# A macaron block on eight cores: another order of the first loads, three rotating PSUM banks, and another order of routing and attention

## The chip, the cores and the metric

One Trainium2 chip, 8 cores. Each core runs the same program on one sequence of 512 tokens; no data passes between cores. The metric is the device time in microseconds (us) of the slowest of the 8 cores, the median of several runs. The cores read their own copies of the weights.

## The reference, cut to what matters

```python
x = x + 0.5 * ffn(layernorm(x))        # first feed-forward  (FFN1)
x = x + attention(layernorm(x))        # second-order Taylor linear attention, 8 heads of 16
x = x + 0.5 * ffn(layernorm(x))        # second feed-forward (FFN2), the same weights

def ffn(x):                            # D, H, O, E, TOPK = 128, 512, 128, 8, 2
    logits = x @ gate_w.T + gate_b
    probs = softmax(logits)
    vals, idx = top_k(probs, 2)
    dense_gate = zeros((N, E)).at[arange(N)[:, None], idx].set(vals)
    h = relu(einsum('nd,edh->neh', x, w1) + b1)
    y = einsum('neh,eho->neo', h, w2) + b2      # every expert, for every token
    return einsum('ne,neo->no', dense_gate, y)

def attention(x):
    q, k, v = rms_norm(x) projected; q, k -> [1, x, x*x^T / sqrt 2]
    out = (q @ (k^T v)) / max(q @ sum(k), eps)
    return out @ w_out
```

All is in float32; the kernel splits each factor into a high and a low part of type fp32r and takes three products (high by high, high by low, low by high).

## The kernel before, in words

**Units.** A feed-forward is a list of blocks (expert, and which half of the 512 tokens, or both), `ORDER`, 13 in each feed-forward. A block is cut into units of work: 32 units in each feed-forward. TensorE's loop `ffn` runs over u = 0 to 34. In step u it does `mm1(u)` (first layer of unit u into a PSUM bank z), then `misc(f, u)` (everything else that has been given a place in the list, by hand), then `mm2(u - 3)` (second layer of the unit three steps back, into a bank y). A bank z goes round over three banks in FFN1; in FFN2 over two for the first eight units. ScalarE's `round_h` takes relu(z) to hh, VectorE's `split_h` (L1115) takes the low part hl, and both feed `mm2`. Each engine has such a loop with hand-written places (`u == 5` and the like), and every engine works strictly in its list's order: an instruction that waits holds up all behind it. A feed-forward's step takes TensorE about 1.4 us where nothing waits.

**y banks.** `Y_BANK` gives the second layer's bank: 0, 1, 2 for the first three blocks, then 0 and 1 in turn; bank 2 is N. `gate_y` (L1137, VectorE) adds b2 and multiplies by the gate's row, and frees the bank.

**Start.** The SP queue issues x's first half (L425), the biases (L426), the first expert's w1 (`load_part(0)`, L402), x's second half (L428), small tables, then the other weights. VectorE takes the statistics of the first half, waits for the second half, takes its statistics, and only then normalises both (`normed`, L1168), since its list has that order. TensorE fills waits with idle matmuls (`keep_busy`, L1067) at some places.

**Weights in FFN1.** `project_weights(e)` (L890) puts an expert's w1 less its last row into a PSUM bank (`projected`: Q for experts 0, 2, 3 and 4, y's bank 1 for 1, M for 5 to 7), ScalarE rounds it (`round_part`, L631), VectorE takes the low part (`split_part`, L1239), and that frees the bank. The steps are `PROJECT_UNIT`, `HI_UNIT` and, for the parts that GpSimd splits, `POOL_LO`.

**Routing.** `logits` (L860), then on VectorE `shift_logits`, `first_expert`, `second_expert` and `gate_values` (L1186 to L1233): small operations, each waiting for the one before. `transpose_gates` turns the gates' table by two sets of matmuls: the plain float32 gates (L868) and the split ones (L870). ScalarE copies both (`copy_gT`, first the plain one). The plain ones go to memory and come back as rows over all partitions (the SP queue's `gate_rows`). For six blocks (`SELECTED`) there is no time for that: `gate_row` (L903) makes the row with a matmul in bank Q, and ScalarE's `copy_row` (L623) takes it into the ring of rows. `LATE_ROWS` and `row_unit` give their steps.

**Around FFN2.** The attention's second half of tokens is done inside FFN2's first steps: `heads_den(1)`, `heads_out(1)`, VectorE's `invert_den`, `divide(1)` (L1287), `project(1)`, `add_attention(1)` (L1251), `statistics` (L1143 to L1159), `normed`, `transpose_xn(LN2 + 1)` (L838), `split_xT`. In VectorE's list the routing of the first half (`shift_logits(1)` to `gate_values(1)`) stands in steps 1 and 2, before `divide(1)` in step 4 and `add_attention(1)` in step 5. The transposes of FFN2's second half stand in TensorE's step 7, those of the gates in steps 3 and 12.

Of the kernel before, what the change touches and what calls it, by code (L numbers as in the profile page):

```python
# [36 lines left out]
P = 128  # L37
NB, T, D = 8, 512, 128
TC = T // P
# [49 lines left out]
Y_BANK = [(0, 1, 2)[q] if q < 3 else (q + 1) % 2 for q in range(len(ORDER))]  # L89
# [27 lines left out]
LATE_ROWS = {0: 7, 1: 8, FIRST_OF[FFN2]: 4, FIRST_OF[FFN2] + 4: 13}  # L117
SELECTED = (0, 1, FIRST_OF[FFN2], FIRST_OF[FFN2] + 1, FIRST_OF[FFN2] + 4, FIRST_OF[FFN2] + 5)
# [3 lines left out]
def row_unit(q):  # L122

    return LATE_ROWS.get(q, last_unit(q) + LAG - 1)


def selected_before(q):

    return sum(p < q for p in SELECTED)


def gate_unit(q):

    return max(LATE_ROWS.get(q, 0) + 1, last_unit(q) + LAG + 1)
# [49 lines left out]
def macaron(nc, x_d, gamma_d, wq_d, wkv_d, wo_d, gw_d, gb_d, w1_d, b1_d, w2_d, b2_d, out_d):  # L184
    with ExitStack() as ctx:
# [6 lines left out]
        def sem(name):  # L192
# [38 lines left out]
        lg, lg2, ex, first, second, gates = (  # L231
            sb(n, [P, TC, E]) for n in ("lg", "lg2", "ex", "first", "second", "gates"))
        red, total, rcp = sb("red", [P, TC]), sb("total", [P, TC]), sb("rcp", [P, TC])
        gates_hl = sb("gates_hl", [P, TC, 2, E], F32R)
        gTs = sb("gTs", [2 * E, T], F32R)
        gTp = sb("gTp", [QUAD + E, T])
        gates_dr = nc.dram_tensor("gates_dr", (E, T), F32, kind="Internal").ap()
# [76 lines left out]
        pick_ready, row_full, row_ready = sem("pick_ready"), sem("row_full"), sem("row_ready")  # L314
        gT_plain, gates_stored = sem("gT_plain"), [sem(f"gates_stored{r}") for r in range(len(ROUTES))]
# [47 lines left out]
        def projected(e):  # L363
            return y[:, 1, :] if e == 1 else Q_bank if e < 5 else M[:, :]
# [30 lines left out]
        def _(sp):  # L395
# [3 lines left out]
            def load_part(n):  # L399
                w, e = parts[n]  # L400
# [26 lines left out]
            load_part(0)  # L427
# [26 lines left out]
        def _(pool):  # L454
# [30 lines left out]
            pool.memset(b1_col[:, :, :], 0.0).then_inc(b1_col_zeroed, 1)  # L485
            pool.wait_ge(ident_ready, 1)
# [54 lines left out]
            def ffn(f):  # L541
                for u in range(UNITS + LAG + 2):
# [12 lines left out]
                    elif u == 6:  # L555
# [21 lines left out]
        def _(act):  # L577
# [22 lines left out]
            def round_xT(o):  # L600
                act.wait_ge(xT_full, o + 1)
                hi = nTh if LN_ATTN <= o < LN2 else xTh
                src = N if o == LN1 + 1 else M
# [6 lines left out]
            def copy_gT(r):  # L610
                act.wait_ge(gT_full, r + 1)
                c = route_chunks(r)
                if r > 0:
                    act.wait_ge(gates_stored[r - 1], 16)
                act.activation(gTp[QUAD:QUAD + E, c.start * P:c.stop * P], M[QUAD:QUAD + E, 0:(c.stop - c.start) * P],
                               ACT.Copy).then_inc(gT_plain, 1)
                act.activation(gTs[:, c.start * P:c.stop * P], M[0:2 * E, 0:(c.stop - c.start) * P], ACT.Copy).then_inc(gT_ready, 1)

            def copy_row(q):

                act.wait_ge(row_full, selected_before(q) + 1)
                need(act, gy_done, q - ROW_RING + 1)
                act.activation(gate[:, q % ROW_RING, 0:width(q)], Q_bank[:, 0:width(q)], ACT.Copy).then_inc(row_ready, 1)  # L623
# [66 lines left out]
            def ffn(f):  # L690
                for u in range(UNITS + LAG + 1):
# [6 lines left out]
                    for q in range(len(ORDER)):  # L698
                        if ffn_of(q) == f and row_unit(q) == u and q in SELECTED:
                            copy_row(q)  # L700
                    if f == FFN1:
                        if u == 3:
                            exps(0)
                        if u == 6:
# [7 lines left out]
                        if u == 30:  # L712
                            round_xT(LN_ATTN)
                        if u in (32, 33):
                            copy_kv(0, u - 32)
                            place_kv(u - 32)
                    else:
                        if u == 0:
                            exps(1)
                        if u == 3:  # L720
                            copy_gT(1)
                        if u == 7:
                            round_xT(LN2 + 1)
                        if u == 9:
                            exps(2)
                        if u == 12:
                            copy_gT(2)

            first_bias()
# [27 lines left out]
        def _(pe):  # L757
# [30 lines left out]
            def mm2(v):  # L788
# [5 lines left out]
                if k == 0:  # L794
                    need(pe, gy_done, last_in(Y_BANK, q) + 1)
                    if q == 1:
                        pe.wait_ge(w_lo[2], 1)
# [6 lines left out]
            def transpose_sum(i):  # L804
# [7 lines left out]
                elif i == NH:  # L812
                    pe.wait_ge(gT_ready, len(ROUTES))
# [17 lines left out]
            def transpose_xn(o):  # L831
# [3 lines left out]
                out = N if o == LN1 + 1 else M  # L835
# [16 lines left out]
            def logits(r):  # L852
                f, c0, c1 = ROUTES[r]
                pe.wait_ge(gw_split, 2)
                xT_ready((LN1, LN2)[f] + (c1 - 1) // HC)
# [8 lines left out]
            def transpose_gates(r):  # L864
                pe.wait_ge(gates_ready, r + 1)
                c0, c1 = ROUTES[r][1:]
                for c in range(c0, c1):
                    pe.matmul(M[QUAD:QUAD + E, (c - c0) * P:(c - c0 + 1) * P], gates[:, c, :], ident[:, :], start=True, stop=True)  # L868
                for c in range(c0, c1):
                    mm = pe.transpose(M[0:2 * E, (c - c0) * P:(c - c0 + 1) * P],  # L870
                                      gates_hl[:, c, :, :].rearrange("p n e -> p (n e)").bitcast(F32), ident[:, :])
                mm.then_inc(gT_full, 1)

            def project_weights(e):
# [8 lines left out]
                elif e == 2:  # L883
                    pe.wait_ge(w_lo[0], 1)
                elif e == 5:
                    pe.wait_ge(gT_ready, 1)
                elif e != 1:
# [566 lines left out]
```

## Time and profile before

| | |
|---|---|
| median of 3 runs | 163.81 us (163.61 to 164.62) |
| the profiled execution's own time | 163.91 us |
| its span, slowest core (core 4) | 162.2 us |
| spans of the others | 157.3 to 159.1 us |
| busy: PE, DVE, ACT, POOL | 144.9, 99.2, 70.6, 47.9 us |
| mean DMA rate | 53 GB/s; 4.2 MB of weights come between 5 and 24 us |

A row of the timeline reads: start in us, length in us, engine, line of the kernel, operation, output<-inputs, shapes, count; the bracket tells how long the engine sat idle before it and what released it. PE is TensorE, DVE VectorE, ACT ScalarE, POOL GpSimd, SPq the SP queue. The granted clock is a share of TensorE's full 2.4 GHz; 0.50 is the lower level, 1.2 GHz.

### The profile page before, as it was taken

The numbers are of one execution on the slowest core, as the hardware profiler recorded it, in microseconds if no ns is written. First come the engines' busy times: TensorE is split into PE (matmuls) and PEld (weight loads), VectorE is DVE, ScalarE is ACT, GpSimd is POOL, SyncE is SP. The second block draws the span as 40 slices with busy tenths as digits, with TensorE's granted clock in tenths as the row PEclk, the third lists the DMA queues.
The fourth block names the chain that finished last, engine by engine and source line by source line (L and its number), as shares of the span: only waits on it lengthen the run. The fifth ranks groups of instructions, "written<-read, shape, count | busy, mean of one in ns | idle before, by whom it ended". The sixth has DMA issues, their size and how long they took to land.

```text
span 162.2 us, 2895 instructions; the slowest of 8 cores (157.3 to 162.2 us)
## 1 busy us (share of the span) xinstructions
PE 144.9 (89%) x1053; PEld 121.1 (75%) x1053; DVE 99.2 (61%) x252; ACT 70.6 (44%) x143; POOL 47.9 (30%) x73
## 2 busy tenths in 40 slices
PE   7649978499999999979896999999896899999993
PEld 7448764367787899979884679768895698878992
DVE  1494784313658677695478473896779447566452
ACT  3035743535766457433572426334342444444410
POOL 3263633003173576531673001000311011131130
PEclk9996999957999999999999999999999999999999
DMA  1699860132011012101000000001000123200201
GB/s 50 155 270 268 231 211 0 40 83 74 0 34 32 4 32 67 43 32 27 0 0 4 0 4 0 6 1 58 8 4 0 19 68 110 69 27 5 32 0 65
DMA packets 10131, 8.65 MB, mean 53 GB/s; under 512 B 1462, under 2 KB 8318, under 8 KB 10118
## 3 DMA queue, kind: packets, MB, share of 16 engines
q1 hardware_dynamic: 10034, 8.45, 19.5%
q8 instruction: 8, 0.13, 0.3%
q14 instruction: 5, 0.04, 0.1%
q10 hardware_dynamic: 84, 0.03, 0.1%
HBM read 8.16 MB, written 0.29 MB: 52 GB/s over the span
## 4 chain that ended last, share of the span: by engine, by line
PE 72%; DVE 15%; ACT 4%; issue 3%; DMA 3%; SPq 1%; POOL 0%; DVEq 0%; ACTq 0%
PE y L759 7%; PE y L760 7%; PE y L761 7%; PE z L780 6%; PE z L785 6%; PE z L781 6%; DVE hl L1115 3%; DMA x<-in_x 3%; PE DEN L785 2%; PE DEN L780 2%; PE DEN L781 2%; ACT hh L581 2%; PE z L759 2%; DVE xn L1168 2%; PE M L890 2%
## 5 line engine op out<-in xcount | busy, mean ns | idle before, releaser
L1115 DVE SCALAR_TENSOR_TENSOR hl<-z,hh 128x512 fp32r<-128x512 f32 x46 | 31.6, 689 | 28.7 <-ACT hh L581 28.3
L581 ACT ACTIVATE hh<-z 128x512 fp32r<-128x512 f32 x46 | 27.4, 597 | 37.2 <-PE z L785 37.1
L759 PE MATMUL y<-hh,w2h 128*128 128x256 f32 (+1 forms) x100 | 32.7, 327 | 0.0
L511 POOL TENSOR_TENSOR acc<-acc,gy 128x256 f32<-128x256 f32 (+1 forms) x18 | 16.7, 927 | 48.1 <-DVE gy L1137 48.1
L760 PE MATMUL y<-hl,w2h 128*128 128x256 f32 (+1 forms) x100 | 30.2, 302 | 0.0
L761 PE MATMUL y<-hh,w2l 128*128 128x256 f32 (+1 forms) x100 | 30.1, 301 | 0.0
L780 PE MATMUL z<-xTh,w1h 128*128 128x256 f32 (+1 forms) x76 | 23.2, 322 | 0.0
L781 PE MATMUL z<-xTh,w1l 128*128 128x256 f32 (+1 forms) x76 | 22.5, 313 | 0.0
L759 PEld LDWEIGHTS y<-hh,w2h 128*128 128x128 f32 x100 | 18.8, 188 | 2.0 <-issue 0.9
L760 PEld LDWEIGHTS y<-hl,w2h 128*128 128x128 f32 x100 | 18.9, 189 | 1.7 <-issue 0.9
L761 PEld LDWEIGHTS y<-hh,w2l 128*128 128x128 f32 x100 | 18.8, 188 | 0.9
L1115 DVE SCALAR_TENSOR_TENSOR hl<-DEN,hh 128x512 fp32r<-128x512 f32 x18 | 12.4, 690 | 10.6 <-ACT hh L581 10.4
L785 PE MATMUL z<-xTl,w1h 128*128 128x256 f32 (+1 forms) x76 | 18.8, 313 | 0.0
L503 POOL TENSOR_TENSOR w2l<-stage,w2h 128x512 fp32r<-128x512 f32 x8 | 10.3, 1283 | 22.4 <-ACT w2h L631 22.4
L581 ACT ACTIVATE hh<-DEN 128x512 fp32r<-128x512 f32 x18 | 10.8, 598 | 13.6 <-PE DEN L785 13.4
L780 PEld LDWEIGHTS z<-xTh,w1h 128*128 128x128 f32 x76 | 15.0, 197 | 1.4 <-issue 0.6
L781 PEld LDWEIGHTS z<-xTh,w1l 128*128 128x128 f32 x76 | 15.0, 198 | 0.8
L457 POOL TENSOR_TENSOR rstd<-var,mhalf 128x2 f32<-128x2 f32 x6 | 4.2, 705 | 36.0 <-DVE var L1159 31.6
L785 PEld LDWEIGHTS z<-xTl,w1h 128*128 128x128 f32 x76 | 12.8, 198 | 0.8
L1137 DVE SCALAR_TENSOR_TENSOR gy<-y,b2c,gate 128x256 f32<-128x256 f32 (+1 forms) x21 | 11.4, 542 | 3.0 <-PE y L761 2.8
L780 PE MATMUL DEN<-xTh,w1h 128*128 128x256 f32 (+1 forms) x28 | 8.9, 334 | 0.0
L781 PE MATMUL DEN<-xTh,w1l 128*128 128x256 f32 (+1 forms) x28 | 8.5, 320 | 0.0
(212 smaller groups left out, 250.0 us busy)
## 6 DMA issues: line engine op xcount, KB each, us to landing
stage<-in_w SPq DMA_DIRECT2D x16, 256.0 KB, 6.9
gate<-gates_dr SPq DMA_DIRECT2D x14, 128.0 KB, 2.9
gate<-gates_dr SPq DMA_DIRECT2D x6, 256.0 KB, 3.2
x<-in_x SPq DMA_DIRECT2D x2, 128.0 KB, 3.6
out<-x SPq DMA_DIRECT2D x2, 128.0 KB, 1.7
phq<-in_wkv SPq DMA_DIRECT2D x1, 128.0 KB, 4.7
phq<-in_wq SPq DMA_DIRECT2D x1, 64.0 KB, 5.0
wo<-in_wo SPq DMA_DIRECT2D x1, 64.0 KB, 4.7
```

The source lines that it names most:

```text
L457: pool.tensor_tensor(rstd[:, chunks(o % NH)], var[:, chunks(o % NH)], mhalf[:, :], ALU.pow).then_inc(rstd_ready, 1)
L503: pool.tensor_tensor(part_lo[n][rows], stage[rows, n, :], part_hi[n][rows].bitcast(F32), ALU.subtract).then_inc(w_lo[n], 1)
L511: pool.tensor_tensor(acc[:, tokens(q)], acc[:, tokens(q)], gy[:, q % 2, 0:width(q)], ALU.add).then_inc(acc_done, 1)
L581: act.activation(hh[:, v % RING, :], z_of(v), ACT.Relu).then_inc(h_hi, 1)
L759: pe.matmul(out, a_hi, b_hi, start=start, stop=False)
L760: pe.matmul(out, a_hi, b_lo, start=False, stop=False)
L761: return pe.matmul(out, a_lo, b_hi, start=False, stop=stop)
L780: pe.matmul(out[:, cc * w:(cc + 1) * w], w1h[:, e, col], x_hi, start=(cc == 0), stop=False)
L781: pe.matmul(out[:, cc * w:(cc + 1) * w], w1l[:, e, col], x_hi, start=False, stop=False)
L785: mm = pe.matmul(out[:, cc * w:(cc + 1) * w], w1h[:, e, col], x_lo, start=False, stop=(cc == len(cols) - 1))
L1115: dve.scalar_tensor_tensor(hl[:, v % RING, :], z_of(v), 0.0, hh[:, v % RING, :].bitcast(F32), ALU.max, ALU.subtract).then_inc(h_lo, 1)
L1137: dve.scalar_tensor_tensor(out, y_of(q), b2c[:, e:e + 1], gate[:, q % ROW_RING, 0:width(q)], ALU.add, ALU.mult).then_inc(gy_done, 1)
```

## The change

The diff does eight things. In the last two functions below, VectorE's, the lines shown are those of FFN2.

1. x's second half is issued in third place of the SP queue; the first expert's w1 (`load_part(0)`) moves to ScalarE's queue, ahead of ScalarE's first work.
2. Two idle matmuls are put before each of the first two `transpose_xn`.
3. `Y_BANK` goes over three banks in each feed-forward. Where the attention uses bank N, two waits are added (`gy_done` before `sum_keys`, `on_ready` before FFN2's third block).
4. `projected` goes over Q, y's bank 1, N, Q, M, Q, M, Q, and the steps of projections and splits move, most of them one to three steps later.
5. The gates' table becomes one of 40 columns (high, low, zeros, plain), turned by one set of transposes; GpSimd fills the zeros once. ScalarE copies the split part first.
6. Rows are made in pairs: one or two matmuls fill bank Q, one copy of 512 columns takes them into a tile of their own, `row_pair`; the pairs stand in steps 8 (FFN1), 7 and 14 (FFN2).
7. The attention's places at the end of FFN1 go one step later (`transpose_xn` 30 to 31, `keys_values` 32 to 33, and what follows on ScalarE and VectorE).
8. In FFN2 VectorE does `divide(1)` in step 3, `add_attention(1)` in step 4, with the first half's routing split up and put behind each; `transpose_xn(LN2 + 1)` goes from step 7 to 6 and to bank Q, the first half's gate transposes from 3 to 6, the second half's from 12 to 13.

```diff
-Y_BANK = [(0, 1, 2)[q] if q < 3 else (q + 1) % 2 for q in range(len(ORDER))]
+Y_BANK = [(q - FIRST_OF[q >= FIRST_OF[1]]) % 3 for q in range(len(ORDER))]
-LATE_ROWS = {0: 7, 1: 8, FIRST_OF[FFN2]: 4, FIRST_OF[FFN2] + 4: 13}
+PAIRS = (0, FIRST_OF[FFN2], FIRST_OF[FFN2] + 4)
+PAIR_UNITS = (8, 7, 14)
+LATE_GATES = {2: 12, FIRST_OF[FFN2] + 2: 10, FIRST_OF[FFN2] + 6: 18}
-PROJECT_UNIT = {1: 1, 2: 2, 3: 4, 4: 6, 5: 9, 6: 12, 7: 15}
+PROJECT_UNIT = {1: 1, 2: 2, 3: 5, 4: 9, 5: 11, 6: 13, 7: 15}
-HI_UNIT = {1: 1, 2: 2, 3: 3, 4: 3, 5: 4, 6: 5, 7: 6, 8: 7, 9: 9, 10: 10, 11: 12, 12: 13, 13: 14, 14: 16, 15: 17}
+HI_UNIT = {1: 1, 2: 2, 3: 4, 4: 3, 5: 7, 6: 6, 7: 9, 8: 10, 9: 11, 10: 12, 11: 13, 12: 14, 13: 15, 14: 16, 15: 17}
-POOL_LO = {1: 1, 3: 3, 5: 5, 7: 7, 9: 9, 11: 12, 13: 14, 15: 17}
+POOL_LO = {1: 1, 3: 4, 5: 7, 7: 9, 9: 12, 11: 14, 13: 16, 15: 18}
         def projected(e):
-            return y[:, 1, :] if e == 1 else Q_bank if e < 5 else M[:, :]
+            return (Q_bank, y[:, 1, :], N[:, :], Q_bank, M[:, :], Q_bank, M[:, :], Q_bank)[e]
...
             sp.dma_start(b1c[:, :], b1_d).then_inc(bias_loaded, 16)
-            load_part(0)
             sp.dma_start(x[:, chunks(1), :], xs[:, chunks(1), :]).then_inc(x_loaded[1], 16)
...
+            act.dma_start(stage[:, 0, :], w1_d[0, :, :]).then_inc(w_loaded[0], 16)
             first_bias()
...
-            def copy_row(q):
+            def copy_rows(i):
...
-                act.activation(gate[:, q % ROW_RING, 0:width(q)], Q_bank[:, 0:width(q)], ACT.Copy).then_inc(row_ready, 1)
+                act.activation(row_pair[:, :, :].rearrange("p a t -> p (a t)"), Q_bank, ACT.Copy).then_inc(row_ready, 1)
...
             def transpose_gates(r):
...
                 for c in range(c0, c1):
-                    pe.matmul(M[QUAD:QUAD + E, (c - c0) * P:(c - c0 + 1) * P], gates[:, c, :], ident[:, :], start=True, stop=True)
-                for c in range(c0, c1):
-                    mm = pe.transpose(M[0:2 * E, (c - c0) * P:(c - c0 + 1) * P],
-                                      gates_hl[:, c, :, :].rearrange("p n e -> p (n e)").bitcast(F32), ident[:, :])
+                    mm = pe.transpose(M[0:QUAD + E, (c - c0) * P:(c - c0 + 1) * P], gates_hl[:, c, :].bitcast(F32), ident[:, :])
...
             project_weights(0)
+            keep_busy(2)
             transpose_xn(LN1)
+            keep_busy(2)
             transpose_xn(LN1 + 1)
...
             def before_split(f, u):
...
-                    if u == 1:
-                        shift_logits(1)
-                        first_expert(1)
-                        second_expert(1)
-                    if u == 2:
+                    if u == 3:
+                        divide(1)
+                    if u == 5:
                         gate_values(1)
...
-                    if u == 4:
-                        divide(1)
             def after_split(f, u):
...
                     if u in (1, 2):
                         invert_den(HC + u - 1)
-                    if u == 5:
+                    if u == 2:
+                        shift_logits(1)
+                        first_expert(1)
+                    if u == 3:
+                        second_expert(1)
+                    if u == 4:
                         add_attention(1)
                         statistics(LN2 + 1)
+                    if u == 5:
+                        normed(LN2 + 1)
                     if u == 6:
-                        normed(LN2 + 1)
-                    if u == 7:
                         split_xT(LN2 + 1)
```

## Rows read from the trace of the kernel before

**Rows 1.** Cores view: span and mean granted TensorE clock, three of eight cores.
```profile
core 1: 157.6 us, clock 1.000
core 2: 157.5 us, clock 0.986
...
core 4: 162.2 us, clock 0.966
```

**Rows 2.** Windows view, core 4: busy PE, PEld, DVE, ACT, POOL; clock; DMA.
```profile
33.00:36.00 3.00, 3.00 (x8) 1.74 (x7) 0.48 (x1) 0.52 (x2) 0.00 (x0) 0.50 0.32 82
```

**Rows 3.** Waits view, TensorE, core 1: us in total, times, longest.
```profile
PE Q L903 <- DVE w1l L1239: 2.2, 1, 2.2
PE N L838 <- DVE xn L1168: 1.9, 1, 1.9
PE Q L890 <- DVE w1l L1239: 1.7, 2, 1.1
PE M L838 <- DVE xn L1168: 1.7, 2, 1.1
...
PE M L868 <- DVE gates_hl L1233: 1.4, 1, 1.4
PE M L838 <- DVE xa L1168: 1.1, 1, 1.1
...
PE Q L903 <- ACT gate L623: 0.7, 1, 0.7
```

**Rows 4.** Chain of waits, core 4: its first pieces (start, length, what).
```profile
1.71 0.42 SPq L402
2.18 4.47 DMA x<-in_x
```

**Rows 5.** Timeline: core 1's first product, then two rows of core 2.
```profile
11.54 0.36 PE L780 MATMUL z<-xTh,w1h 128*128 128x256 f32 x1
...
4.99 0.49 DVE L1143 BATCH_NORM_STATS2 stats<-x 128x6 f32<-128x128 f32 x2 [1.10 <-DMA x<-in_x]
...
9.90 0.36 PE L780 MATMUL z<-xTh,w1h 128*128 128x256 f32 x1
```

**Rows 6.** Timeline, core 1, TensorE in FFN1: step 4, gate transposes, second row, step 12.
```profile
17.77 0.39 PE L780 MATMUL z<-xTh,w1h 128*128 128x512 f32 x1
...
25.27 1.04 PE L868 MATMUL M<-ident,gates 128*8 128x128 f32 x8
...
32.38 0.38 PE L903 MATMUL Q<-gTs,pick 16*128 16x256 f32 x1
...
38.56 0.40 PE L780 MATMUL z<-xTh,w1h 128*128 128x512 f32 x1
```

**Rows 7.** Timeline, core 1, FFN2: ScalarE's hh of unit 2; TensorE's steps 3, 15.
```profile
100.38 0.60 ACT L581 ACTIVATE hh<-z 128x512 fp32r<-128x512 f32 x1 [1.37 <-PE z L785]
...
101.85 0.39 PE L780 MATMUL z<-xTh,w1h 128*128 128x256 f32 x1
...
126.44 0.28 PE L780 MATMUL z<-xTh,w1h 128*128 128x256 f32 x1
```

**Rows 8.** Timeline, core 1, VectorE in FFN2's first steps.
```profile
97.67 0.18 DVE L1186 TENSOR_REDUCE lg<-M 128x16 f32<-128x32 f32 x1
...
99.96 0.69 DVE L1115 SCALAR_TENSOR_TENSOR hl<-z,hh 128x512 fp32r<-128x512 f32 x1
...
101.75 0.11 DVE L1223 TENSOR_TENSOR second<-rank,red 128x16 f32<-128x16 f32 x1
...
104.94 0.41 DVE L1287 TENSOR_TENSOR stage<-N,stage 128x256 f32<-128x256 f32 x1
...
108.21 0.41 DVE L1251 TENSOR_TENSOR x<-M,x 128x256 f32<-128x256 f32 x1
...
109.47 0.17 DVE L1159 TENSOR_SCALAR var<-mv 128x2 f32<-128x2 f32 x1
...
110.54 0.59 DVE L1168 TENSOR_SCALAR xn<-x,mv,rstd 128x127 f32<-128x127 f32 x2
```

More of the change, by code:

```diff
@@ L230, in macaron @@
         gy, acc = sb("gy", [P, 2, T]), sb("acc", [P, T])
-        lg, lg2, ex, first, second, gates = (
-            sb(n, [P, TC, E]) for n in ("lg", "lg2", "ex", "first", "second", "gates"))
+        lg, lg2, ex, first, second = (sb(n, [P, TC, E]) for n in ("lg", "lg2", "ex", "first", "second"))
         red, total, rcp = sb("red", [P, TC]), sb("total", [P, TC]), sb("rcp", [P, TC])
-        gates_hl = sb("gates_hl", [P, TC, 2, E], F32R)
+        gates_hl = sb("gates_hl", [P, TC, QUAD + E], F32R)
         gTs = sb("gTs", [2 * E, T], F32R)
         gTp = sb("gTp", [QUAD + E, T])
+        row_pair = sb("row_pair", [P, 2, TH])
         gates_dr = nc.dram_tensor("gates_dr", (E, T), F32, kind="Internal").ap()
@@ L697, in ffn @@
                         round_h(f * UNITS + u)
-                    for q in range(len(ORDER)):
-                        if ffn_of(q) == f and row_unit(q) == u and q in SELECTED:
-                            copy_row(q)
+                    for i, q in enumerate(PAIRS):
+                        if ffn_of(q) == f and PAIR_UNITS[i] == u:
+                            copy_rows(i)
                     if f == FFN1:
@@ L834, in transpose_xn @@
                     pe.wait_ge(kv_copied, TC)
-                out = N if o == LN1 + 1 else M
+                if o == LN2 + 1:
+                    pe.wait_ge(den_floored, TC)
+                out = from_bank(o)
                 for c in range(HC):
@@ L891, in project_weights, with gate_rows @@
                           start=(e != 0), stop=True).then_inc(w_projected[e], 1)
-            def gate_row(q):
-                if q == 0:
-                    pe.wait_ge(w_lo[8], 1)
+            def gate_rows(i):
+                q = PAIRS[i]
                 pe.wait_ge(gT_ready, route_of(q) + 1)
-                if q == 0:
+                if i == 0:
+                    pe.wait_ge(w_lo[6], 1)
                     pe.wait_ge(pick_ready, 1)
-                if q == FIRST_OF[FFN2]:
-                    pe.wait_ge(den_floored, TC)
-                need(pe, row_ready, selected_before(q))
-                pe.matmul(Q_bank[:, 0:width(q)], pick[:, ORDER[q][1], :], gTs[:, tokens(q)],
-                          start=True, stop=True).then_inc(row_full, 1)
+                    pe.matmul(Q_bank, pick[:, ORDER[q][1], :], gTs[:, :], start=True, stop=True).then_inc(row_full, 1)
+                else:
+                    if i == 1:
+                        pe.wait_ge(xT_lo, LN2 + 2)
+                    else:
+                        pe.wait_ge(row_ready, i)
+                    for n in range(2):
+                        mm = pe.matmul(Q[:, n, :], pick[:, ORDER[q + n][1], :], gTs[:, tokens(q)], start=(n == 0), stop=(n == 1))
+                    mm.then_inc(row_full, 1)
             def centre_weights():
@@ L1026, in misc @@
                             project_weights(e)
-                for q in range(len(ORDER)):
-                    if ffn_of(q) == f and row_unit(q) == u and q in SELECTED:
-                        gate_row(q)
+                for i, q in enumerate(PAIRS):
+                    if ffn_of(q) == f and PAIR_UNITS[i] == u:
+                        gate_rows(i)
                 if f == FFN1:
@@ L1085, in _ @@
             pe.wait_ge(attn_cst, 2)
+            pe.wait_ge(gy_done, FIRST_OF[FFN2])
             sum_keys(0)
@@ L1123, in gate_y @@
                 if q in SELECTED:
-                    dve.wait_ge(row_ready, selected_before(q) + 1)
+                    dve.wait_ge(row_ready, pair_of(q) + 1)
+                    row = row_pair[:, SELECTED.index(q) % 2, :]
                 else:
                     dve.wait_ge(row_loaded[q % ROW_RING], loads_of(q))
+                    row = gate[:, q % ROW_RING, 0:width(q)]
                 if q in OPENING:
@@ L1136, in gate_y @@
                         dve.wait_ge(res_full, (RES1, RES2)[ffn_of(q - 2)] + CLOSING.index(q - 2) % NH + 1)
-                dve.scalar_tensor_tensor(out, y_of(q), b2c[:, e:e + 1], gate[:, q % ROW_RING, 0:width(q)],
+                dve.scalar_tensor_tensor(out, y_of(q), b2c[:, e:e + 1], row,
                                          ALU.add, ALU.mult).then_inc(gy_done, 1)
```

108 lines of the change are left out of this document (61 added, 47 removed).

## The prediction

> **What bounds the kernel now.** I read the cores first. The metric is the slowest of eight cores: core 4 spans 162.2 us, core 1 157.6 at a clock of 1.000 [rows 1]. The page of the profile shows core 4 alone, so I ask how it differs from core 1. The windows of core 4 answer: TensorE at the lower of its two levels, 0.50, about 33 us [rows 2]. A mean clock of 0.966 means 0.034 x 162.2 / 0.5 = 11 us at 1.2 GHz. Such stretches cost 162.2 - 157.6 = 4.6 us. So there are two questions: what the change does to an undisturbed core, and what to the stretches of low clock. I work out the first on core 1 and then put a price on the second.
>
> In core 1's waits [rows 3] TensorE stands still for other engines in three places. Start: 1.9 for xn, and about 1.1 of the 1.7 of the other xn row. FFN1's steps 4 to 8: 1.7 (two waits) and 2.2 on VectorE's split of a weight, before a projection or a row may overwrite bank Q; the reader is to see that the bank is what is waited for, not the weight. FFN2's first steps: the rest of the 1.7 (0.6), 1.4 for the gates, 0.7 for ScalarE's copy of a row; and 1.1 at the end of FFN1 (xa). Elsewhere in both feed-forwards TensorE is busy throughout, so what goes from these places goes from the end.
>
> **The change part by part.**
>
> *Early x.* The chain of waits begins with x's second half: w1 is issued before it, and x lands 4.47 after its issue at 2.18, at 6.65 [rows 4]. VectorE's statistics, both normalisations, ScalarE's rounding of w1 and the first product stand in one line behind it. Core 2 is an experiment ready made: there x landed by 4.99 and the first product began at 9.90 [rows 5], on core 1 at 11.54. So 1.65 earlier in x is 1.6 earlier in work. The change issues x where w1 stood, at 1.71, ahead of nothing large in its own queue. I take core 2's 1.6. The lower bound is the issue alone, 2.18 - 1.71 = 0.5; the upper 2.4, if x lands some 0.8 before core 2's, after which the projection of w1 is late. w1 itself may land later than now; project_weights(0) would then wait. Its issue, 0.42 [rows 4], now stands ahead of ScalarE's bias work, which waits for a load anyhow: nothing, at most 0.4. GpSimd's one memset more stands ahead of the diagonal for the projection, which waits for w1: nothing.
> The Trainium skill ("Trainium Kernel Development and Optimization", Key Constraints) speaks against more: transfers issued by SP, ACT and POOL run on the same 16 DMA engines and interleave, and several issuers save only issue time. By that rule w1 is still in x's way and the gain is 0.5. Whether it holds here, the trace of before can't show, as all large loads are in one queue. It is a rival below.
>
> The four idle matmuls lie in TensorE's waits for xn (1.9 and 1.1 [rows 3]); I cost them at nothing. If x came so early that nothing was waited for, they would cost under 1 us. They shorten the idle time ahead of the first product.
>
> *FFN1, steps 4 to 11.* Before, step 4 begins at 17.77 and step 12 at 38.56 [rows 6]: 20.8. Experts 1 to 5 are projected by then in both versions. Off come the waits for splits, 1.7 + 2.2 = 3.9 [rows 3]; four transposes instead of twelve matmuls, since the plain set of eight passes, 1.04 [rows 6], goes and the other keeps its number; and of two rows of 0.38 one (the pair is one matmul), 0.4. That is 5.3. What is late next? Expert 3 now goes to Q at step 5, which was freed by expert 0 long before; expert 4 goes to M at step 9, behind the copy of gates in step 7; the row pair at step 8 waits for expert 3's split in VectorE's step 6. VectorE's routing is as long as before, and TensorE comes to the gates' transposes one step (1.4) later in the list, so I see VectorE about 1 ahead there. ScalarE copies the split gates first, so the pair's matmul finds them. The rows from memory start no earlier than ScalarE's second copy, but their first user goes from step 11 to 12. Bounds: 2.6 (half of the waits return at another place) to 5.9 (small gaps behind the waits go too). I take 5.3. The three y banks let gate_y lag by a block more; where TensorE is already busy throughout, that is worth nothing.
>
> *End of FFN1.* transpose_xn is one step later than now, 1.4 against a wait of 1.1 [rows 3]; the wait goes, 1.1 (bounds 0 and 1.4). keys_values moves with it, but its next users, transpose_sum(1) and the keys' features, follow two steps of second layer. ScalarE's kv copies then stand nearer to their users; if that cover is too short, it costs up to 1 and the gain is gone. The two added waits on bank N (gy_done, on_ready) are for work done well before them; nothing.
>
> *FFN2, steps 3 to 14.* TensorE's step 3 begins at 101.85, step 15 at 126.44 [rows 7]. Removed: waits of 0.6 + 1.4 + 0.7 = 2.7; the plain transposes of two routes, four chunks, half of 1.04 [rows 6] for each two, so 1.0 in all. Against it stands a new wait. VectorE's chain to the second half's xn now runs without a break from hh of unit 2, ready at 100.38 + 0.60 = 101.0 [rows 7]. The work of before from 97.67 to 104.94 + 0.41 = 105.35 [rows 8] has no gap: 7.7 us with the whole routing, three splits, two inversions, the division. After the change the same stretch has one inversion less (99.96 to 101.75 is a split of 0.69 and an inversion of 1.1), one split more, then add_attention and statistics (108.21 to 109.64, 1.4) and xn (0.6 [rows 8]): 7.7 - 1.1 + 0.7 + 1.4 + 0.6 = 9.3. So xn is ready at 110.3, against 110.54 + 0.59 = 111.1 before. TensorE gets there sooner than that: three steps of 1.4, one first layer of 0.7, the projection 0.4 and some 0.7 in which that waits for divide(1): 101.85 + 6.0 = 107.9. (A step of 1.4 is the 24.6 of these 12 steps, less 2.7 of waits and some 5 of other work.) It waits 2.3, and the gates' transposes and the second layer are queued behind. The row matmuls stay as many. Sum: -2.7 - 1.0 + 0.7 + 2.3 = -0.7. In step 13 VectorE's second routing has one step more, so the 1.4 doesn't return. Bounds: -2.5 (VectorE hits fewer collisions) and +1.5 (the 1.4 comes back beside the new wait).
>
> **Sum for an undisturbed core.** 157.6 - 1.6 - 5.3 - 1.1 - 0.7 = 148.9.
>
> **The clock.** The start's and FFN1's idle time shrinks, and with it what made the stretches of before. The new wait of 2.3 in FFN2, shortly after one of 0.7, is as long as the 2.2 of FFN1 [rows 3] behind which core 4 fell [rows 2]. Core 2's clock of 0.986 is some 4 us at the lower level; it was 1.6 ahead and ended level with core 1 [rows 1], so its one stretch cost 1.5. I expect one such on the slowest of eight cores: 148.9 + 1.5 = 150.4 of span. Before, 163.91 - 162.2 = 1.7 lay outside the span, and 163.91 is 0.1 above the median. 150.4 + 1.7 - 0.1 = 152.0.
>
> **The rivals.**
> - *No core falls*: 148.9 + 1.6 = 150.5. For it: core 1 went through all gaps of before at full clock. Against: it takes just one of eight.
> - *The slowest core falls twice, or long*, as core 4 did: 148.9 + 4.6 + 1.6 = 155.1. For it: two gaps (start, FFN2) remain.
> - *Early x isn't early*: the gain is the issue's 0.5 instead of 1.6, so 152.0 + 1.1 = 153.1. For it: w1 still goes to the same memory at the same time; against: core 2, where x was through early with w1 ahead of it. (This is also what the Trainium skill's rule above would give.)
> - *FFN1's waits move* to the gates' copy or the rows from memory: 2.7 less gain, 154.7. Against: the banks are freed early in VectorE's list.
> - *Slower than before*: FFN2's gap drops the clock, and in the steps behind it, where VectorE paces TensorE, it doesn't come back. At 1.2 GHz a stretch costs half its length; 163.8 - 150.5 = 13.3 is reached by 27 us at the lower level, and the rest of the kernel (some 45) would give 173. Against: core 4 had 11 us in all, and came back each time.
>
> **How the numbers follow.** One fall 0.47; none 0.17; two 0.17; x not early 0.09; FFN1's waits moved 0.06; slower by the clock 0.02; an unseen wait that eats the gain 0.02. The range takes in the first five with the bounds of FFN2 and x: 148.8 to 156.2. Within 1% (1.6 us, about what a measurement of this kernel tells from no change) 0.03, slower 0.02, faster 0.95.
>
> **What would show it.** Right: x's statistics by 5 us on most cores, the first product near 9.9; no wait of TensorE on L1239 at the projections; step 12 of FFN1 about 15.5 after step 4; one set of gate transposes; a wait of some 2 us before transpose_xn(LN2 + 1) in step 6; spans of most cores about 148.9. Wrong: x landing at 6 us or later; TensorE waiting for gTs, row_pair or a row from memory; most cores over 151; a wait on VectorE at step 13.

## The result, and the profile after

The changed kernel takes 152.91 us (152.2 to 153.62), the kernel before 163.97 beside it: a ratio of 0.932, 95% interval 0.924 to 0.940. Forecast were 152.0 and a range of 148.8 to 156.2. The profiled execution took 152.2, with a span of 150.5. A second set of runs of the same kernel, beside the last experiments, gave 152.63 and a ratio of 0.9385 (0.9325 to 0.9445); the versions below are compared with that.

The cores view of the changed kernel, four of eight (against [rows 1]):

```profile
core 1: 147.2 us, clock 1.000
core 2: 150.5 us, clock 0.977
core 3: 149.7 us, clock 1.000
...
core 6: 148.9 us, clock 0.989
```

Three kinds of core are to be seen: undisturbed ones (core 1), two whose clock fell (2 and 6), and some that are late at a clock of 1.000 (3, with 5 and 7). The forecast had the first two kinds. On core 1, TensorE's waits (against [rows 3]):

```profile
PE Q L846 <- DVE xn L1189: 1.8, 1, 1.8
PE N L973 <- DVE stage L1285: 1.5, 2, 1.2
PE M L853 <- DVE x L1266: 1.3, 1, 1.3
...
PE N L846 <- DVE xn L1189: 0.6, 1, 0.6
PE M L1024 <- DVE stage L1309: 0.6, 1, 0.6
```

The waits for splits of W1 (`w1l`) are gone from the list; the first row is the new wait in step 6 of FFN2, forecast as 2.3, and the last the forecast 0.7 for the divide. The timeline of core 1 (start, duration, what): statistics of x's two halves, first product, step 4, gate transposes, row pair, step 12 of FFN1 (against [rows 5, 6]), then steps 3, 12 and 15 of FFN2 (against [rows 7]):

```profile
3.80 0.49 DVE L1164 BATCH_NORM_STATS2 stats<-x 128x6 f32<-128x128 f32 x2 [2.73 <-DMA x<-in_x]
...
4.68 0.48 DVE L1164 BATCH_NORM_STATS2 stats<-x 128x6 f32<-128x128 f32 x2
...
9.54 0.36 PE L784 MATMUL z<-xTh,w1h 128*128 128x256 f32 x1
...
15.73 0.39 PE L784 MATMUL z<-xTh,w1h 128*128 128x512 f32 x1
...
21.46 0.60 PE L880 MATMUL M<-ident,gates_hl 128*40 128x128 f32 x4
...
23.40 0.50 PE L913 MATMUL Q<-gTs,pick 16*128 16x512 f32 x1
...
30.55 0.39 PE L784 MATMUL z<-xTh,w1h 128*128 128x512 f32 x1
...
93.12 0.39 PE L784 MATMUL z<-xTh,w1h 128*128 128x256 f32 x1
...
110.67 0.28 PE L784 MATMUL z<-xTh,w1h 128*128 128x256 f32 x1
...
116.12 0.28 PE L784 MATMUL z<-xTh,w1h 128*128 128x256 f32 x1
```

Step 12 of FFN2 before, core 1:

```profile
118.37 0.28 PE L780 MATMUL z<-xTh,w1h 128*128 128x256 f32 x1
```

Between such marks, core 1 (157.6 to 147.2: 10.4 less, forecast 8.7), in us:

```
stretch                                          before  changed  differs  forecast
start to the first product                        11.54     9.54    -2.0      -1.6
first product to step 4 of FFN1                    6.23     6.19     0         0
step 4 to step 12 of FFN1                         20.79    14.82    -6.0      -5.3
step 12 to the transposes of sum's 2nd half       36.50    35.05    -1.45     -1.1
these to VectorE's addition into x                 1.09     1.88    +0.8       0
step 3 to step 12 of FFN2                         16.52    17.55    +1.0  } 
step 12 to step 15 of FFN2                         8.07     5.45    -2.6  }   -0.7
all else                                                            -0.1       0
```

The +0.8 was not foreseen. It stands between the feed-forwards, where the diff only moves a step of key features. GpSimd, VectorE and TensorE there, core 1, changed and then before:

```profile
63.77 3.63 POOL L542 TENSOR_TENSOR stage<-kv 128x896 f32<-128x896 f32 x2
...
65.65 1.90 DVE L1285 SCALAR_TENSOR_TENSOR stage<-kv 128x128 f32<-128x128 f32 x1
67.48 0.41 DVE L1266 SCALAR_TENSOR_TENSOR x<-M,x 128x256 f32<-128x256 f32 x1
...
67.94 0.44 PE L853 MATMUL M<-ident,x 128*128 128x128 f32 x2 [1.29 <-DVE x L1266]
```

```profile
73.67 0.28 DVE L1263 SCALAR_TENSOR_TENSOR stage<-kv 128x128 f32<-128x128 f32 x1
...
74.52 3.58 POOL L539 TENSOR_TENSOR stage<-kv 128x896 f32<-128x896 f32 x2
...
76.63 0.44 PE L845 MATMUL M<-ident,x 128*128 128x128 f32 x2 [0.52 <-DVE x L1244]
```

VectorE's product for the key features (L1285, L1263 before) took 0.28 before, when GpSimd's two products began behind it. Now it falls into the second one and ends just behind it; the addition that TensorE wants (L1266) is queued behind, and TensorE waits 1.29 instead of 0.52.

Steps 3 to 12 of FFN2, where VectorE's new order stands, have become longer; the gain there is all in the second routing, steps 12 to 15. The forecast gave one number for both rows. Put into their places, its terms come to +1.9 for steps 3 to 12 (the new waits of 2.3 and 0.7, less 0.6 and 0.5) and to -2.6 for steps 12 to 15.

The clock fell on core 2 right behind the 1.8 us wait. Windows of core 2: busy PE, PEld, DVE, ACT, POOL; granted clock; DMA:

```profile
99.00:102.00 3.00, 1.12 (x11) 0.92 (x10) 2.82 (x15) 0.69 (x2) 0.69 (x1) 1.00 0.00 0
102.00:105.00 3.00, 3.00 (x18) 2.67 (x15) 0.67 (x2) 1.50 (x4) 0.00 (x0) 0.63 0.01 3
105.00:108.00 3.00, 3.00 (x15) 2.87 (x14) 1.57 (x3) 0.71 (x2) 0.73 (x1) 0.50 0.18 62
108.00:111.00 3.00, 3.00 (x22) 3.00 (x21) 1.83 (x8) 0.88 (x2) 0.00 (x0) 0.73 0.13 31
```

With PE busy for all 3.00 us, 15 matmuls run in a window at 0.50 (1.2 GHz), 22 at 0.73. From step 3 to 15 of FFN2 core 2 needs 25.9 us, core 6 24.5, core 1 23.0: the falls cost 2.9 and 1.5.

Core 3 was late from the start. Its TensorE rows, then the same three of core 1:

```profile
5.06 0.37 PE L835 MATMUL DEN<-ident,b1c 128*32 128x128 f32 x1 [1.01 <-DMA b1c<-in_b]
...
6.08 1.91 PE L889 MATMUL Q<-ident,b_col 128*128 128x128 f32 x8
7.79 1.91 PE L903 MATMUL Q<-stage,less_last 128*128 128x512 f32 x2
```

```profile
4.47 0.27 PE L835 MATMUL DEN<-ident,b1c 128*32 128x128 f32 x1 [0.42 <-DMA b1c<-in_b]
...
5.02 1.06 PE L889 MATMUL Q<-ident,b_col 128*128 128x128 f32 x8
5.92 1.02 PE L903 MATMUL Q<-stage,less_last 128*128 128x512 f32 x2
```

The bias rows land 0.6 later, and the work behind them takes nearly twice as long, though the windows view gives a granted clock of 1.00 for this stretch on both cores. Core 3's first product begins at 11.97 instead of 9.54.

### The profile page after: what moved, and what is told of

Its sections match the earlier page's. It is cut to its first block, busy times and chain, and to the rows that moved or that the text cites. A ratio compares the mean times of both kernels' runs of the same rounds, so it can differ in the third digit from the quotient of the medians.

```text
span 150.5 us, 2875 instructions; the slowest of 8 cores (147.2 to 150.5 us)
## 1 busy us (share of the span) xinstructions
PE 140.5 (93%) x1044; PEld 121.0 (80%) x1044; DVE 99.7 (66%) x252; ACT 70.1 (47%) x140; POOL 48.1 (32%) x74
## 4 chain that ended last, share of the span: by engine, by line
PE 80%; DVE 12%; issue 2%; DMA 2%; ACT 2%; SPq 0%; DVEq 0%
PE z L784 7%; PE z L789 6%; PE z L785 6%; PE y L765 6%; PE y L764 6%; PE y L763 6%; PE N L763 4%; PE N L764 3%; PE N L765 3%; PE DEN L789 2%; PE DEN L784 2%; PE DEN L785 2%; PE Q L903 2%; PE y L1083 2%; DMA b1c<-in_b 2%
## 5 line engine op out<-in xcount | busy, mean ns | idle before, releaser
L763 PE MATMUL y<-hh,w2h 128*128 128x256 f32 (+1 forms) x72 | 24.1, 335 | 0.0
L784 PE MATMUL z<-xTh,w1h 128*128 128x256 f32 (+1 forms) x76 | 22.7, 317 | 0.0
L765 PE MATMUL y<-hh,w2l 128*128 128x256 f32 (+1 forms) x72 | 22.0, 305 | 0.0
L764 PE MATMUL y<-hl,w2h 128*128 128x256 f32 (+1 forms) x72 | 21.9, 304 | 0.0
L764 PEld LDWEIGHTS y<-hl,w2h 128*128 128x128 f32 x72 | 13.6, 189 | 1.7 <-issue 1.2
L763 PEld LDWEIGHTS y<-hh,w2h 128*128 128x128 f32 x72 | 13.5, 188 | 1.7 <-issue 0.7
L765 PEld LDWEIGHTS y<-hh,w2l 128*128 128x128 f32 x72 | 13.6, 189 | 0.7
L763 PE MATMUL N<-hh,w2h 128*128 128x256 f32 (+1 forms) x32 | 11.5, 360 | 0.0
L764 PE MATMUL N<-hl,w2h 128*128 128x256 f32 (+1 forms) x32 | 10.3, 321 | 0.0
L765 PE MATMUL N<-hh,w2l 128*128 128x256 f32 (+1 forms) x32 | 10.2, 319 | 0.0
```

The lines of the kernel that those rows point to most:

```text
L763: pe.matmul(out, a_hi, b_hi, start=start, stop=False)
L764: pe.matmul(out, a_hi, b_lo, start=False, stop=False)
L765: return pe.matmul(out, a_lo, b_hi, start=False, stop=stop)
L784: pe.matmul(out[:, cc * w:(cc + 1) * w], w1h[:, e, col], x_hi, start=(cc == 0), stop=False)
```

## The experiments

Each is the changed kernel with one edit (in 4, banks and steps go back together), until the last three.

**1. W1 ahead of x again.**

```diff
             sp.dma_start(b1c[:, :], b1_d).then_inc(bias_loaded, 16)
+            load_part(0)
             sp.dma_start(x[:, chunks(1), :], xs[:, chunks(1), :]).then_inc(x_loaded[1], 16)
...
-            act.dma_start(stage[:, 0, :], w1_d[0, :, :]).then_inc(w_loaded[0], 16)
```

> The changed kernel with its early x undone: expert 0's W1 is issued on SP's queue ahead of the second half of x again, all else as changed. Theory (the order of the loads is what brought x early): the first product of a core that does not start late begins near 11.5 us instead of 9.5 on core 1, and the span of such a core at full clock grows by about 2.0 us. Rival (the change saved only the time of issuing, 0.4 to 0.5 us, and the rest of the gain at the start came from the fillers between the transposes): the first product begins near 10.0 and the span grows by 0.5.

Core 1, x's second half and the first product:

```profile
6.55 0.48 DVE L1163 BATCH_NORM_STATS2 stats<-x 128x6 f32<-128x128 f32 x2 [2.32 <-DMA x<-in_x]
...
11.46 0.37 PE L783 MATMUL z<-xTh,w1h 128*128 128x256 f32 x1
```

1.9 us later, both, and core 1's span is 149.3 instead of 147.2: the theory. The whole kernel does not show it: 152.9, ratio 0.9406 (0.932 to 0.949), not told apart from 0.9385. Here no core has the doubled projection of W1 that core 3 showed above, so the slowest core, which sets the time, may have lost less than core 1; that these runs don't settle.

**2. All loads on SP, W1 behind x.**

```diff
             sp.dma_start(x[:, chunks(1), :], xs[:, chunks(1), :]).then_inc(x_loaded[1], 16)
+            load_part(0)
...
-            act.dma_start(stage[:, 0, :], w1_d[0, :, :]).then_inc(w_loaded[0], 16)
```

> The changed kernel with expert 0's W1 issued by SP again, but right behind the second half of x instead of on ScalarE's queue. Theory (the order counts, the queue does not): the second half of x is there as early as in the changed kernel and the first product begins within 0.5 us of 9.5; the first half of x and the bias rows may land some 0.3 us earlier, as nothing is loaded beside them. Rival (a queue of its own is what made room): the first product is 1 to 2 us later because of x, or up to 1 us later because W1 itself lands late.

Core 1, x's two halves:

```profile
2.82 0.49 DVE L1163 BATCH_NORM_STATS2 stats<-x 128x6 f32<-128x128 f32 x2 [1.75 <-DMA x<-in_x]
...
4.56 0.49 DVE L1163 BATCH_NORM_STATS2 stats<-x 128x6 f32<-128x128 f32 x2 [0.76 <-DMA x<-in_x]
```

The first half is there 1.0 sooner than with W1 on ScalarE's queue, the second 0.1 sooner, and the first product begins between 9.08 and 9.96 on all eight cores: the theory. 150.83 us, ratio 0.927 (0.919 to 0.934), which just overlaps the changed kernel's interval. So order made x early, and for x the second queue gave nothing. For the weights it did: with all loads on SP, TensorE on core 1 waits 0.7 and 0.4 for parts of W1, its step 4 begins at 16.57 instead of 15.73, and it spans 148.0 instead of 147.2. By the Trainium skill ("Trainium Kernel Development and Optimization", Key Constraints) transfers of all issuers interleave on the same 16 DMA engines; this trace agrees, with 3.64 to 4.42 on the eight cores for x's first half beside W1, and 2.82 to 3.26 without it. The prediction made of that rule a rival that keeps x's second half late; what decided here was the place in the order.

**3. Old banks at the new steps.**

```diff
-            return (Q_bank, y[:, 1, :], N[:, :], Q_bank, M[:, :], Q_bank, M[:, :], Q_bank)[e]
+            return y[:, 1, :] if e == 1 else Q_bank if e < 5 else M[:, :]
```

The waits ahead of the projections are those of each bank's last reader.

> The changed kernel with the projections of experts 2 to 7 back in their old banks (2, 3, 4 in Q one after the other, 5, 6, 7 in M one after the other), at the new steps; each waits for the split that empties its bank. Theory (the banks are what was waited for): TensorE waits for W1's splits again in steps 4 to 12, 2 to 4 us in all, and the stretch from step 4 to step 12 of the first feed-forward grows from 14.8 towards 17 to 19 us. Rival (to move the projections to later steps is enough, as the split of each expert before is done by then): no wait of over 0.5 us, and the stretch stays within 0.5 us of 14.8.

Waits of TensorE, core 1:

```profile
PE M L904 <- DVE w1l L1262: 1.4, 2, 0.7
```

Each theory is right for half of it. Steps 4 to 12 take 14.84, as in the changed kernel, where the theory had 17 to 19: for experts 3 and 4, whose projections waited before, later steps are enough. The loss is behind step 12, where 6 and 7 follow 5 in M: steps 12 to 31 take 31.4 us instead of 29.5. 153.65 us, ratio 0.946 (0.938 to 0.954).

**4. Old banks and old steps.** The lists of steps go back as well, in PROJECT_UNIT, HI_UNIT and POOL_LO:

```diff
-PROJECT_UNIT = {1: 1, 2: 2, 3: 5, 4: 9, 5: 11, 6: 13, 7: 15}
+PROJECT_UNIT = {1: 1, 2: 2, 3: 4, 4: 6, 5: 9, 6: 12, 7: 15}
```

> The changed kernel with the projections of experts 2 to 7 in their old banks and at their old steps (the roundings and splits of W at their old steps too); the gates' single transposes and the row pairs stay as changed. Theory (the rotation of banks together with the later steps took 3.9 us of waits out of the first feed-forward): the waits for W1's splits return and a core at full clock is 2.5 to 4 us longer than in the changed kernel, within steps 4 to 12 mostly. Rival (the gain there came from the single transposes and the row pair alone): under 0.5 us longer.

Two rows of TensorE in core 1's timeline:

```profile
18.30 1.13 PE L903 MATMUL Q<-stage,less_last 128*128 128x512 f32 x2 [0.84 <-DVE w1l L1261]
...
22.83 1.12 PE L903 MATMUL Q<-stage,less_last 128*128 128x512 f32 x2 [0.61 <-DVE w1l L1261]
```

The waits are back, and steps 4 to 12 take 17.36 on core 2, against 14.80 in the changed kernel: +2.6, the theory. (Core 1 takes 17.13; its step 4 began late, so it waited less.) 154.47 us, ratio 0.948 (0.942 to 0.954). The two rows hold 1.45 of idle time, but their steps are 1.12 and 0.88 longer than a step with a projection that doesn't wait (3.37 and 3.13 against 2.25): each wait costs 0.27 more than its row says. New banks at the old steps were not run.

**5. The old order of FFN2's first steps.** VectorE's part of the edit (TensorE, ScalarE and GpSimd go back with it, the transposes into M):

```diff
-                    if u == 3:
-                        divide(1)
-                    if u == 5:
+                    if u == 1:
+                        shift_logits(1)
+                        first_expert(1)
+                        second_expert(1)
+                    if u == 2:
                         gate_values(1)
+                    if u == 4:
+                        divide(1)
...
-                    if u == 2:
-                        shift_logits(1)
-                        first_expert(1)
-                    if u == 3:
-                        second_expert(1)
-                    if u == 4:
+                    if u == 5:
                         add_attention(1)
                         statistics(LN2 + 1)
-                    if u == 5:
+                    if u == 6:
                         normed(LN2 + 1)
```

> The changed kernel with the first steps of the second feed-forward in their old order on VectorE, ScalarE, GpSimd and TensorE (routing first, then the attention's second half, its transposes into M); single-transpose gates and row pairs stay. Theory (the new order itself costs, as TensorE now waits 1.8 us for the normalised x and 0.6 for the divide, against 0.6 and the two waits for gates before): a core at full clock is 0.5 to 1.8 us shorter than in the changed kernel, and no core's clock falls behind that step. Rival (the new order is what gained in the second feed-forward): a core at full clock is 0.5 to 1.7 us longer.

Core 1, TensorE's row that waits for xn, and its step 3:

```profile
94.58 0.39 PE L785 MATMUL z<-xTh,w1h 128*128 128x256 f32 x1
...
102.93 0.44 PE L847 MATMUL M<-ident,xn 128*128 128x128 f32 x2 [0.46 <-DVE xn L1190]
```

The theory, and by more than its upper end. Steps 3 to 15 take 20.97 instead of 23.00, so a core with its first product before 10 us spans 145.1 to 145.5, and no core fell: 0 of 32 cores of its four executions have a mean clock below 0.995, against 10 of 32 and 15 of 48 in the two sets of the changed kernel. 149.01 us, ratio 0.917 (0.912 to 0.923).

The rows say why. From step 3 the transposes of xn come 8.35 later here and 8.24 in the changed kernel: VectorE has xn ready at nearly the same time in either order. The new order only takes TensorE there a step sooner, with less to do ahead of it, so it waits 1.8 instead of 0.5, and 0.6 for the divide on top. All four engines' lists go back at once here; VectorE's new order with TensorE's old step was not run.

**6. Fillers in the 1.8 us pause.**

```diff
+                        fill_gap(7)
                         transpose_xn(LN2 + 1)
```

where fill_gap issues seven products of a constant tile into N.

> The changed kernel with seven filler products (128 columns each) into the bank N ahead of the second half's transposes in step 6 of the second feed-forward, where TensorE waits 1.8 us for the normalised x. Theory (TensorE's pause there is what lets the clock fall on some cores): no core shows a lower clock behind step 6, an undisturbed core's span stays within 0.3 us, and the slowest core is 1.5 to 3 us shorter wherever the changed kernel had a fall. Rival (the fall does not hang on this pause): cores still fall to half clock within 102 to 112 us.

Windows of core 2:

```profile
99.00:102.00 3.00, 2.96 (x26) 2.77 (x25) 2.79 (x16) 1.20 (x2) 0.69 (x1) 1.00 0.00 0
102.00:105.00 3.00, 2.80 (x21) 2.51 (x22) 1.23 (x4) 1.71 (x5) 0.00 (x0) 1.00 0.01 3
```

None of 32 cores has a mean clock below 0.995, a core that starts in time keeps its span (147.2 to 147.4), and the slowest core, 149.0, is now one that starts late. 150.8 us, ratio 0.926 (0.921 to 0.932), below the changed kernel's interval in the second set (0.9325 to 0.9445), not below that of the first (0.924 to 0.940). The pause is what lets the clock fall; against the second set the falls are worth some 1.2% (150.8 against 152.63).

**7. The key features behind the addition.** key_features(0, 0) moves from step 35 to just ahead of key_features(0, 1).

> The changed kernel with VectorE's features of the first half of the keys moved from step 35 of the first feed-forward to behind the addition that the attention's second half waits for. Theory (the addition of 1.90 us instead of 0.28 ran beside GpSimd's products on the same tile, and VectorE came 0.8 us late with x because of it and of what stood ahead): TensorE waits 0.8 us less for x ahead of the transposes of the sum's second half, and the span is 0.5 to 0.8 us shorter. Rival (the work only moves behind it, where TensorE wants the keys' features next): the wait moves on and the span stays within 0.2 us.

```profile
67.49 0.44 PE L853 MATMUL M<-ident,x 128*128 128x128 f32 x2 [0.52 <-DVE x L1266]
...
68.70 0.28 DVE L1285 SCALAR_TENSOR_TENSOR stage<-kv 128x128 f32<-128x128 f32 x1
```

In these rows of core 1 the product (the expectation calls it an addition) takes 0.28 again and TensorE waits 0.52 instead of 1.29. From the last step of FFN1 to the first of FFN2 it is 25.98 instead of 26.70: the theory. 151.01 us, ratio 0.927 (0.921 to 0.934); this interval just overlaps the changed kernel's, so the 0.7 is read from the core. The Trainium skill ("SBUF — State Buffer", SBUF: two separate sides) has VectorE and GpSimd share one pair of ports as an exclusive lock, for a VectorE instruction with two inputs in SBUF among others: whoever starts second is blocked until the first ends. This trace agrees: 1.90 instead of 0.28, ending with GpSimd's product.

**8. Without the fillers at the start.** Both keep_busy(2) beside project_weights(0) and transpose_xn(LN1) go.

> The changed kernel without the two pairs of filler products beside the transposes of x at the start. Theory (they hide behind the waits for the normalised x and cost nothing; they are not what brought the start forward): the first product stays within 0.2 us of 9.5 on cores that do not start late, and as many cores start late as before. Rival (they keep TensorE's early work from running at its slow durations): more than three cores start 1.5 to 2.4 us late, or the early steps take longer.

The first product lies between 9.52 and 10.98; one core, not more than three, is at 11 us, and that behind two waits for xn (0.83 and 1.89). 152.28 us. So neither: the fillers have no effect that these runs show. The expected 9.5 did not hold on five of eight cores, where xn is late and TensorE waits up to 1.9 for it; when x's second half lands varies between cores and executions by more than the 0.2 that was expected.

**9 to 12. Together.** The changed kernel again, and three versions with the edits of 5 and 7: one with the loads of 2; one with W1 on ScalarE's queue, as changed; and one with that and the bias rows issued ahead of x's first half.

> The changed kernel once more, unaltered, beside the three versions below. Both theories: a core that neither starts late nor falls in clock spans 147 to 147.5 us, at least one core of eight falls behind step 6 of the second feed-forward in most executions, and the slowest core is at 149.5 to 151.5.

> The changed kernel with three edits together: the first steps of the second feed-forward in their old order, the keys' features behind the addition, and expert 0's W1 issued by SP behind the second half of x. Theory (the gains of the three add up, as they lie in different places of TensorE's path): a core at full clock is 147.2 - 2.0 - 0.75 = 144.4 us long, no core falls, none starts late, the slowest is near 145.5, and the time is 147 to 147.5. Rival (one gain is given back at the next wait): a core at full clock is at 145.2 or more and the time is over 148.

> The same as the version above, but with W1 left on ScalarE's queue as in the changed kernel. Theory (with W1 loaded beside x's first half and the bias rows, the bias rows land late on some cores and these start late): undisturbed cores at 144.4 us as above, but one to three cores with a first product at 11 us or later and the slowest core 0.5 to 2 us longer, so the time is 148 to 149. Rival (late starts have nothing to do with the loads): both versions have as many late cores, and the same time.

> The version with W1 on ScalarE's queue, and the bias rows issued ahead of x's first half. Theory (it is the late bias rows that leave TensorE waiting and then slow at the start): the bias rows are there before TensorE asks for them, no core starts later than 10.5 us, and the time is that of the version with all loads on SP within 0.5 us. Rival (W1 beside x is itself what hurts, as x's first half lands late): cores still start late and the time stays at that of the version with W1 on ScalarE's queue.

```
version                          us median (all runs)     ratio (95%)              slowest core in the profile
changed, again                   152.63 (152.11-155.02)   0.9385 (0.9325-0.9445)   150.4
5, 7 and all loads on SP         147.39 (147.10-148.40)   0.9071 (0.9016-0.9127)   145.5
5, 7, W1 on ScalarE's queue      148.08 (147.36-148.35)   0.9101 (0.9048-0.9154)   146.6
5, 7, the same, bias rows first  147.36 (147.09-147.81)   0.9062 (0.9007-0.9118)   145.8
```

The gains add up: from step 4 to the end of TensorE's last product core 1 needs 126.1 in the first version, 128.9 in the changed kernel: 2.8, as 2.0 + 0.75 asks. No core of 144 in the three versions falls. The changed kernel behaved as expected, with two differences: its profile shows no late core this time (first products 9.41 to 10.02), and in one of six executions, 155.02 us, a core spans 153.3, above the expected 151.5.

The late starts follow the bias rows. With W1 on ScalarE's queue, three cores start at 11.19 to 11.60; core 4 and, under it, the same core with the bias rows first:

```profile
4.91 0.37 PE L836 MATMUL DEN<-ident,b1c 128*32 128x128 f32 x1 [0.86 <-DMA b1c<-in_b]
...
5.93 1.91 PE L890 MATMUL Q<-ident,b_col 128*128 128x128 f32 x8
7.63 1.91 PE L904 MATMUL Q<-stage,less_last 128*128 128x512 f32 x2
```

```profile
3.84 0.42 PE L836 MATMUL DEN<-ident,b1c 128*32 128x128 f32 x1
...
4.91 1.06 PE L890 MATMUL Q<-ident,b_col 128*128 128x128 f32 x8
5.81 1.02 PE L904 MATMUL Q<-stage,less_last 128*128 128x512 f32 x2
```

Over all profiles, W1's projection took 1.5 us or more on 14 of the 72 cores with W1 beside x and the bias rows behind x's first half, each time with the bias rows in use no sooner than at 4.76 us; with any other order of loads on none of 32. Late bias rows alone don't suffice (cores with 4.83 to 4.99 were quick), and the last version's single profile would not settle it: three of the nine profiles behind these 72 cores have no such core either. The eight products ahead of the projection take 1.91 also where the bias rows are early (1.92 on core 0 of the last version, in use at 3.92); only the slow projection goes with late ones. The expected 10.5 was missed on one core, 10.87, whose x was late. Between the versions with and without late cores the times differ by 0.7 us, but their intervals overlap, so what the late starts cost a whole execution is a hint, not a result.

## Why the prediction was right, and where not

152.0 was 0.9 below the measured time, and the largest terms were right in place. That it came so near is partly luck: an undisturbed core 1.7 shorter than forecast and a fall 1.4 longer offset each other.

*Early x*: in place, and mis-sized: 2.0 against 1.6. On core 1 VectorE takes x's second half right behind the first (4.68), which core 2 of before [rows 5] could not show. Experiments 1 and 2 give it to the order of issue. The rival with 0.5 falls. But it is a gain of core 1: experiment 1 takes it back and the kernel's time doesn't move (152.9), so that the slowest core gained 1.6 by it is not shown. That the first half would come as before was taken for granted, and is wrong: it comes at 3.80, as W1 now runs beside it; and the bias rows, whose landing no sentence spoke of, come late.

*FFN1, steps 4 to 12*: 6.0 against 5.3, just past its upper bound of 5.9. Experiment 4 puts 2.6 of it on banks and steps, where the term had 1.7 for the projections' waits [rows 3]: each of the two costs 0.27 more than its idle row, and 0.3 comes back at the row pair. The other 3.4 is about what the row's wait of 2.2, the plain transposes of 1.04 [rows 6] and part of a row make; no run takes these apart. The banks themselves were needed, by experiment 3, only for the last experts, which the term did not count; for the others the step alone was enough.

*End of FFN1*: -1.45 against -1.1, just past its bound of 1.4, of which 0.8 is given back in the collision, which I had not looked for: the moved step was costed by who waits for it, not by what would run beside it.

*FFN2*: -1.6 against -0.7. The 2.6 of the second routing was there to 0.1 (1.4 for the gates, 0.7 for the copy, half of 1.04). The new waits were over-sized: 1.8 and 0.6 instead of 2.3 and 0.7, as TensorE came to step 6 0.4 later than reckoned and xn 0.2 sooner. That the new order loses by itself was in the terms (0.7 + 2.3 - 0.6 = 2.4; experiment 5 gives 2.0), but one sum of -0.7 hid it: all that steps 3 to 15 gained came from the other edits, the second routing's later step and the single transposes as far as the marks tell, and without the new order they would have gained 3.6.

*The clock*: one fall on the slowest core, at the wait named, as forecast with 0.47. The price of 1.5 was core 6's; core 2, the slowest, paid 2.9. Experiment 6 shows the pause as the cause. Undisturbed 147.2 instead of 148.9 and the fall 2.9 instead of 1.5, with core 2's 0.4 later start, make the 150.5 against a forecast span of 150.4.

*The late start* on three cores was not foreseen. It did not set the kernel's time here, as core 2 was later still.

Open stays why TensorE's early work runs at nearly double durations behind a late bias row on some cores and not on others, and what early x is worth to the slowest core. No run takes back by itself the three y banks, the single transposes, the row pairs or the later places at the end of FFN1; their share is read from the marks.

## What to carry to other kernels

When a step's producer is the bottleneck of its stretch, a new order of its list may not bring the result sooner; look first at whether the consumer merely arrives earlier and waits. Price such an edit by itself, and not within a sum of several. A pause of under 2 us in a busy TensorE can cost more behind it than in itself; fill it, or move the waiting instruction a step later, as in the old order, which was 2.0 us shorter. For loads, put those wanted first at the head of the queue, small ones included: a large load on a second queue ran beside them and held them up, and once the small rows were first (147.36 us) it was as good as one queue (147.39).

## What the runs showed of the hardware

- A 128x128 VectorE product with two inputs in SBUF took 1.90 us beside GpSimd's products on the same tiles, 0.28 otherwise.
- A wait of TensorE for a bank cost 0.27 us more than its idle row, twice in experiment 4 (0.84 and 0.61 of idle time, 1.12 and 0.88 of longer steps).
- A pause of 1.8 us was followed by a lower granted clock on about a third of the cores and not on the others, and never once it was filled or cut to 0.5; the price of one such fall was 1.5 or 2.9 in the profiled executions.
- The same eight early products of TensorE took from 1.06 to 1.92 us, on cores of one execution, with the granted clock shown as 1.00.
